# An attention layer fused with a top-2 expert layer: a ring of ten row buffers, an earlier expert table, and weights kept across the table's two halves

### Which function is being tuned?

```python
x = x + attn(layernorm(x))          # attn adds its own input once more
x = x + ffn(layernorm(x))

def attn(x):
    q, k, v = split(einsum('btd,ed->bte', rms_norm(x), w_qkv))
    q, k = rms_norm(q), rms_norm(k)
    w = exp(k); kv = cumsum(w * v, axis=1); w = cumsum(w, axis=1)
    y = sigmoid(q) * kv / (w + 1e-6)
    u, g = split(einsum('bte,fe->btf', y, w_swiglu))
    return x + einsum('btd,ed->bte', u * silu(g), w_out)

def ffn(h):                          # 8 experts, 2 of them for each token
    logits = h @ router_weight.T + router_bias
    topk = top_k(softmax(logits), 2)
    y = einsum('th,ehk->tek', h, weight) + bias
    return y[topk].sum()             # the two chosen experts, added
```

```
48: 234 458 287 347 63 186 393 336 179 213 30 143 319 325 346 39 166 472 249 47 166 328 43 177 341 19 88 150
56: 276 537 338 408 68 217 456 399 205 238 34 159 373 383 420 43 194 554 287 55 188 381 46 204 388 27 99 191
64: 305 617 380 476 81 255 520 459 232 287 42 183 412 446 480 48 228 620 334 63 203 427 52 225 454 30 110 223
```

### What was edited?

The ring XG gets ten buffers: two in a tensor of its own (XGA), five where they were, three in the space of XX (`gather(7)` waits for the last x1). The tables get a tensor of their own (`tab`). The early table is made from 48 token tiles (EB = 5, ET = 48) and fixes 18 expert tiles; it stands at iterations TT_I = 56 and IT_I = 57, and block 6 is routed by itself in iterations 60 to 62. Gathers 0 and 1 are issued at the end of iteration 62, and gt(0) and mm(0) stand inside the attention's end, with gl(0), xb(0) and ya(0). The late table is made one tile sooner, but the placements go three to a tile, and from tile 12 on GpSimd issues up to two gathers for one scatter until the ring is full. If there are more than 8 early runs, the last 8 are kept for the late half, whose tiles of these pairs come first. The biases lie two slots further on, so that the first eight loads wait for other buffers, and SP takes slot, flag and pair with shifts. The descriptor scratch of GpSimd's DMAs (`dynamic_dma_scratch_size`) goes from 16384, its default, to 8192 bytes a partition. The core of the diff:

```diff
-EARLY = 20
+EARLY = 18
-    EB = NB - 2
+    EB = NB - 3
+    ET = BLK * (EB + 1)
-        NXG = 5
-        XG = [B[:, at0 + n * ROW:at0 + (n + 1) * ROW] for n in range(NXG)]
+        XGA = sb("XGA", [128, 2 * ROW])
+        XG = [XGA[:, n * ROW:(n + 1) * ROW] for n in range(2)]
+        XG += [B[:, 20 * 512 + 32 + n * ROW:20 * 512 + 32 + (n + 1) * ROW] for n in range(5)]
+        XG += [B[:, 12 * 512 + n * ROW:12 * 512 + (n + 1) * ROW] for n in range(3)]
+        NXG = len(XG)
-        RM_I = [BLK * b + BLK - 1 + 7 for b in range(NB - 2)] + [BLK * EB + BLK - 1 + 6]
-        TT_I, IT_I = Z - 1, Z
-        RM_J, TT_J, IT_J = 5, 9, 11
+        RM_I = [BLK * b + BLK - 1 + 7 for b in range(NB - 1)]
+        RM_I[EB] -= 1
+        TT_I, IT_I = RM_I[EB] + 3, RM_I[EB] + 4
+        RM_J, TT_J, IT_J = 4, 8, 10
+        NEAR = IT_J + 2
 # sync_program, load_pair
-                    for name in (("TQ",), ("yl",), ("xx",), (), (), ("XT",), ("kv", "TW"), ("TKV",))[t]:
+                    for name in (("xx",), (), (), ("XT",), ("kv", "TW"), ("TKV",), ("TQ",), ("yl",))[t]:
-                e.dma_start(B[:, bass.ds(slot * 512, 512)], pbd[bass.ds(pair, 1), :].broadcast_to([128, H]),
+                e.dma_start(B[:, bass.ds(((slot + 2) & 7) * 512, 512)], pbd[bass.ds(pair, 1), :].broadcast_to([128, H]),
 # pool_program
-                for b in range(EB + 1):
+                for b in range(NB - 1):
                     if i > RM_I[b]:
-                        for _ in range(8 if b == EB else 4):
+                        for _ in range(4):
...
+                if i == Z - 1:
+                    gather(0)
+                    gather(1)
-            for J in range(NXG - 1):
+            for J in range(2, 5):
                 gather(J)
             yl(Z)
             x2n(Z - 1)
             x2n(Z)
+            while sent < BLK * (NB - 1):
+                place(sent)
+                sent += 1
+            asked_ids, asked = False, 5
             for J in range(1, NJ):
                 scatter(J - 1)
+                for _ in range(3):
+                    if sent < T and J > RM_J:
+                        place(sent)
+                        sent += 1
+                if sent == T and J > TT_J and not asked_ids:
                     read_ids(1)
-                if J + NXG - 2 < NJ:
-                    gather(J + NXG - 2)
+                    asked_ids = True
+                for _ in range(2):
+                    if asked < min(J + NXG, EARLY if J < NEAR else NJ):
+                        gather(asked)
+                        asked += 1
 # scalar_program
             hh(Z - 1)
+            a.wait_ge(s["rt"], tab_done[0])
+            xn(0)
             x2t(Z - 2)
+            gh(0)
             yh(Z)
...
 # vector_program
-                m = 1 if i < RM_I[EB] - 1 else 2 if i < RM_I[EB] else 4
+                if i == ET + BLK - 1 + 5:
+                    routing[0] = next_block()
+                m = 2 if RM_I[EB] - 1 <= i <= IT_I + 1 else 1
...
             scan(Z)
             hl(Z - 1)
+            gl(0)
             y_chain(Z)
...
-            side(4)
             lg(Z - 2)
             hl(Z)
-            gl(0)
             gl(1)
+            xb(0)
+            ya(0)
             x2l(Z - 1)
             x1(Z)
-            for J in range(NJ):
+            for J in range(1, NJ):
...
-                side(10)
+                side(12)
 # tensor_program
             pe_h(Z - 1)
+            gt(0)
             om(Z - 1)
             pe_r(Z - 2)
             pe_lt(Z - 3)
+            mm(0)
             gm(Z)
...
-    nc = bacc.Bacc("TRN2", target_bir_lowering=False, num_devices=1)
+    nc = bacc.Bacc("TRN2", target_bir_lowering=False, num_devices=1, dynamic_dma_scratch_size=8192)
```

More of the change, by code:

```diff
@@ L80, in build_program @@
         SU = [blk(26), blk(27)]
-        NXG = 5
-        at0 = 20 * 512 + 32
-        XG = [B[:, at0 + n * ROW:at0 + (n + 1) * ROW] for n in range(NXG)]
[L84 to L90, removed]
+        tab = sb("tab", [128, 3 * NJ + 256])
+        idx = tab[:, 0:NJ].bitcast(u32)
+        tc, tw = [tab[0:1, (1 + n) * NJ:(2 + n) * NJ].bitcast(i32) for n in range(2)]
+        idi = tab[0:LATE, 3 * NJ:3 * NJ + 128].bitcast(i32)
+        idf = tab[0:LATE, 3 * NJ + 128:3 * NJ + 256]
+        XGA = sb("XGA", [128, 2 * ROW])
[3 more added lines that the diff above has]
+        NXG = len(XG)
         XN = [blk(26), TH_]
@@ L251, in load_pair @@
                 code = e.value_load(tc[0:1, t:t + 1], min_val=0, max_val=NP * 16 - 1)
-                slot, new, pair = code % 8, (code // 8) % 2, code // 16
+                slot, new, pair = code & 7, (code >> 3) & 1, code >> 4
                 e.dma_start(Rf[:, bass.ds(slot * 4096, 4096)],
@@ L382, in place @@
                 p.indirect_dma_start(ixd, bass.IndirectOffsetOnAxis(ap=pot[:, t:t + 1], axis=0),
[L383 removed]
+                                     tok[:, t:t + 1], None).then_inc(dscat[t // (ET)], 16)
             def read_ids(late):
[L386 to L387 removed]
+                lo, nj = (ET, LATE) if late else (0, EARLY)
+                hi = T if late else ET
                 p.wait_ge(dscat[late], 16 * (hi - lo))
@@ L395, in gather @@
                     p.wait_ge(s["rt"], ids_made[0])
-                    for t in (BLK * (EB + 1) - 2, BLK * (EB + 1) - 1):
+                    for t in (ET - 2, ET - 1):
                         p.wait_ge(dx1st[t % 2], nth(t, 2))
+                if J == 2:
                     p.wait_ge(s["ua"], NU)
-                    p.wait_ge(s["ul"], NU)
+                if J == 7:
+                    p.wait_ge(s["x1"], T)
                 if J == EARLY:
@@ L601, in scalar_program @@
             hh(Z)
[L602 to L605, removed]
+            xn(1)
+            gh(1)
             x2t(Z - 1)
@@ L839, in table @@
                 ise, cume = early[:, 2:2 + NP], hold
-                nrun, big = early[:, 0:1], early[:, 1:2]
+                nrun, res, gone = early[:, 0:1], early[:, 1:2], rtmp[:, 231:232]
                 j0, nj = (EARLY, LATE) if late else (0, EARLY)
                 now = slice(j0, j0 + nj)
-                if not late:
-                    v.wait_ge(s["ul"], NU)
                 ready()
@@ L1013, in table @@
                     ready()
[L1014 to L1025, removed]
-                    v.tensor_scalar(newq[:, :], c, big, None, ALU.max).then_inc(s["rt"], 1)
+                    v.scalar_tensor_tensor(out=runq[:, :], in0=ge, scalar=5.0, in1=c,
+                                           op0=ALU.add, op1=ALU.add).then_inc(s["rt"], 1)
                     yield
@@ L1034, in early_block, with next_block @@
                 yield from table(0)
+            def next_block():
+                yield from route(EB + 1)
             v.memset(brc[:, :], 0.0).then_inc(s["setup"], 1)
@@ L1340, in tensor_program @@
             pe_lg(Z - 1)
-            for J in range(NJ):
-                if 1 < J + 1 < NJ:
+            for J in range(1, NJ):
+                if J + 1 < NJ:
                     gt(J + 1)
                 mm(J)
-                if J == 0:
+                if J == 1:
                     pe_r(Z)
                     pe_lt(Z - 1)
-                if J == 1:
+                if J == 2:
                     pe_lg(Z)
-                if J == 2:
+                if J == 3:
                     pe_lt(Z)
@@ L1357, in tensor_program @@
                     ids(1)
-        base = [24 * b for b in range(NB - 1)] + [24 * (NB - 2) + 25 + 41]
+        base = [24 * b for b in range(EB + 1)] + [24 * EB + 25 + 40, 24 * EB + 25 + 40 + 24]
         marks_made = [n + 20 for n in base]
-        ranks_read = [n + (22 if b >= EB else 21) for b, n in enumerate(base)]
-        placed = [n + (25 if b >= EB else 24) for b, n in enumerate(base)]
+        ranks_read = [n + (22 if b in (EB, NB - 1) else 21) for b, n in enumerate(base)]
+        placed = [n + (25 if b in (EB, NB - 1) else 24) for b, n in enumerate(base)]
         rows_made = [placed[EB] + 27, placed[NB - 1] + 33]
```

56 lines of the change are left out of this document (29 added, 27 removed).

### What does the profiler show before the change?

The page is one execution under the profiler, slowest core; times in us unless marked ns, Lnnn a source line. Parts: engine busy times, 40 slices in busy tenths (PEclk is TensorE's granted clock), DMA queues, the critical chain, the costliest instruction groups (busy, mean ns, idle before and its releaser), DMA issues. The chain is left out here.

```text
span 1821.2 us, 27290 instructions
## 1 busy us (share of the span) xinstructions
PE 1660.9 (91%) x8218; PEld 1343.9 (74%) x8218; DVE 1182.8 (65%) x2351; ACT 572.9 (31%) x1070; POOL 988.4 (54%) x1309
## 2 busy tenths in 40 slices
PE   4999999999999999999999999999876677888777
PEld 3788888888888888888878888887755565666555
DVE  5677767777777777777777778678755344444333
ACT  3233333333333333333333333332222222223222
POOL 2446556765675666567656665764424444344343
PEclk8999999999999999999999999999987889899888
DMA  5023322332233323323333233232057987557785
GB/s 204 15 76 102 105 93 99 123 128 94 96 126 105 116 95 128 104 94 117 129 104 116 93 122 135 93 117 78 30 200 258 317 286 262 176 179 269 271 285 185
DMA packets 135497, 260.66 MB, mean 143 GB/s; under 512 B 17608, under 2 KB 18386, under 8 KB 135355
## 3 DMA queue, kind: packets, MB, share of 16 engines
q1 hardware_dynamic: 118554, 224.71, 35.5%
q0 software_dynamic: 16800, 34.21, 5.6%
HBM read 299.50 MB, written 101.11 MB: 220 GB/s over the span
## 5 line engine op out<-in xcount | busy, mean ns | idle before, releaser
L677 DVE RECIPROCAL B<-B 128x512 f32<-128x512 f32 x64 | 214.6, 3353 | 2.2
L412 POOL DMA_INDIRECT out_dram<-B x91 | 92.6, 1018 | 227.1 <-DVE B L751 213.0
L645 DVE TENSOR_TENSOR F<-pX,F 128x512 fp32r<-128x512 f32 x64 | 44.3, 692 | 196.4 <-ACT F L480 196.4
L329 POOL TENSOR_SCALAR sa<-ss 128x1 f32<-128x1 f32 x128 | 26.9, 210 | 258.8 <-ACT B L495 258.4
L343 POOL TENSOR_TENSOR F<-B,F 128x512 fp32r<-128x512 f32 x64 | 82.5, 1289 | 134.4 <-ACT F L519 134.4
L369 POOL TENSOR_TENSOR B<-B 128x512 f32<-128x512 f32 x112 | 142.4, 1292 | 0.0
L374 POOL TENSOR_TENSOR R<-B,R 128x512 fp32r<-128x512 f32 x112 | 142.3, 1291 | 0.0
L562 ACT ACTIVATE B<-B 128x512 f32<-128x512 f32 x91 | 73.8, 811 | 173.7 <-DMA B<-x_scratch,B 173.6
L1149 PE MATMUL pK<-R,F 128*128 128x512 f32 x256 | 107.2, 419 | 12.5 <-DVE B L665 10.6
L1149 PE MATMUL pG<-R,F 128*128 128x512 f32 x256 | 107.7, 421 | 7.9 <-POOL F L343 7.9
L407 POOL DMA_INDIRECT B<-x_scratch,B x91 | 94.9, 1043 | 31.7 <-issue 27.9
(11 more groups left out here) (220 smaller groups left out, 4729.7 us busy)
## 6 DMA issues: line engine op xcount, KB each, us to landing
R<-pair_weights SPq DMA_DIRECT2D x91, 2048.0 KB
pair_weights<-R SPq DMA_DIRECT2D x112, 512.0 KB, 3.1
B<-in_wm SPq DMA_DIRECT2D x112, 256.0 KB
B<-pair_biases SPq DMA_DIRECT2D x91, 256.0 KB
x_scratch<-B SPq DMA_DIRECT2D x64, 264.0 KB, 2.1
B<-in_x SPq DMA_DIRECT2D x64, 256.0 KB
B<-in_wm SPq DMA_DIRECT2D x7, 1024.0 KB
B<-x_scratch,B POOLq DMA_INDIRECT x91
```

The costliest lines, as they stand in the source:

```text
L412: p.indirect_dma_start(od, bass.IndirectOffsetOnAxis(ap=idx[:, J:J + 1], axis=0), YO[J % 3], None, bounds_check=T * 128 - 1, oob_is_err=Fa ...
L645: v.tensor_tensor(fr(1)[0], pX[:, :], fr(0)[1], ALU.subtract).then_inc(s["xl"], 1)
L677: v.reciprocal(DD, DD).then_inc(s["rec"], 1)
```

### How long did it take before?

| what | us |
|---|---|
| median of 3 runs | 1814.38 |
| lowest and highest run | 1811.29, 1823.56 |
| the profiled execution | 1823.09 |
| its span in the profile | 1821.2 |
| mean granted TensorE clock | 0.96 of full |
| PE busy | 1660.9 (91% of the span) |
| DVE busy | 1182.8 (65%) |
| POOL busy | 988.4 (54%) |
| ACT busy | 572.9 (31%) |

### What happened to the run time?

The edit saved 6.4% of the run time.

The kernel with the change takes **1702.4 us** (median of four runs, 1701.4 to 1706.4) beside 1819.0 for the kernel before on the same chip (1811.3 to 1826.0): ratio 0.936, 95% interval 0.932 to 0.941. The span of the profiled execution is 1700.6 us in place of 1821.2, the mean granted clock 0.985 in place of 0.96. The forecast was 1693.

What follows compares the result with a forecast made beforehand. Attention bound by TensorE, expert tiles by the 14.8 us scatter-gather turn; with the deeper ring, PE, then DMA. Terms -1-26-94 = -121 give span 1700, profiled 1702, less 8.7: 1693 us; range 1655 to 1740.

Steps and rivals of the forecast that it cites:

- Up to add 1: Attention's end to expert tile 1's final add: add 1 at 1363 us, -1 us, bounds -12 to +6.
- Iterations 53 to 58 will lose the same: Attention iterations 53 to 58: early-table steps moved there cost VectorE about 4 us, as at iterations 60 to 62 before.
- Tiles 1 to 18: Expert tiles from add 1 to add 18: 78 us in place of 104.4, -26 us, bounds 68 to 92.
- The 5 us for loads 14 to 17: Tiles 1 to 18: weight loads of tiles 14 to 17 add 5 us to the 73 summed by tile.
- Tiles 18 to 90: Expert tiles, add 18 to add 90: 252 us in place of 345.9, -94 us, bounds 235 to 272.
- The 347 GB/s: DMA rate assumed from product 32 on: 67.7 MB take 195 us, where PE wants 186.
- B: DMA at 321 GB/s or output-ring landings of 10 us bound tiles 18 to 90: total 1713 to 1736; chance 0.17.
- just hidden: Output ring, three deep: buffer free 7.4 to 9.5 us after an add, within three tiles, 9.6 us.
- A: PE alone bounds the expert tiles, DMA absorbing unevenness: stage 3 235, stage 2 72, total 1670 us; chance 0.12.
- C: GpSimd's issue bounds tiles 18 to 90, held by bias adds: 3.35 us a tile, total 1704; chance 0.06.
- D: Halved descriptor scratch limits indirect transfers: with two in flight 7.5 us a tile, about 2040 us; chance 0.02.
- E: Gathers still land late, behind loads; gain only from six fewer loads: 1773 to 1814 us; chance 0.03.

### Why was the prediction right, and where its terms weren't?

The forecast for the whole was 9.4 us (0.6%) low, inside its range, and the mechanism is the one forecast: the late gathers went with the ring, PE at full clock bounds most of the stage, and DMA comes next. The span was forecast at 1700 and is 1700.6, and that closeness is luck: the stages' errors cancel (+2.3, +7.5, -8.4, and -0.9 behind add 90). Nearly all of the 9.4 are the 8.7 by which the profiled execution of before stood above its median: I took them off, and the change's execution has no such distance (1702.44, median 1702.4). The 1814.4 of three runs was itself a low one, for the later medians of before were 1817 to 1819. In the ratio the forecast was -6.7%, the result -6.4%.

- *Up to add 1* (-1 forecast, +1.3 measured). y_chain(63) came 9.8 us behind the product before it, forecast 10 to 10.4: right. "Iterations 53 to 58 will lose the same" 4 us was the wrong step. From y_chain(50) to (58) 9 us were lost (171.1, before 162.0), and 12.6 when the change ran again. Moving VectorE's steps earlier put them beside GpSimd's unit sums, and there a step of 0.2 us costs 1.2. The rows chosen had these steps without such neighbours, but the trace of before had the price: a step that elsewhere takes 0.2 to 0.3 us, beside `yl`,

```profile
1241.16 1.29 POOL L343 TENSOR_TENSOR F<-B,F 128x512 fp32r<-128x512 f32 x1 [2.58 <-ACT F L519]
```

```profile
1241.38 1.15 DVE L795 TENSOR_TENSOR rtmp<-revf,rtmp 128x64 f32<-128x64 f32 x1
```

  The load of product 0 (6.9 us of wait) was not foreseen either: SP's order puts it behind the last attention stores. The stall for the placements in iteration 63 went, as forecast.
- *Tiles 1 to 18* (78 forecast, 85.9 measured). Tile 2 took 6.0 us (5), tiles 3 to 7 29.9 (26.5), tile 9 8.3 (3.5, the output ring), tile 10 11.5 (9, the ids), tile 11 4.5 (3.2). The 5 us for loads 14 to 17 weren't needed: those tiles ran at 3.2, because the waits at 9 and 10 had given the loads time. The kernels with the ids later show the other side of it: what tile 10 gives up, tile 17 partly asks for.
- *Tiles 18 to 90* (252 forecast, 243.6 measured). Tiles 18 to 32 took 45.0 us; 15 x 3.25 = 49 counted one tile too many, since from add 18 to add 32 there are 14. From add 32 to add 90 it was 198.6 against 195 + 8: 12.6 us over PE's 186, in single stalls from tile 65 on, of which PE's waits for loads are 9.7 (2.5 for pK, 5.0 for pQ, 2.2 for pV). The 347 GB/s of the earlier trace rows were no ceiling: from 1600 to 1650 us it was 383. Nor were they the most before, as the prediction took them (and 0.86 to 0.89 as the most share over 50 us, for *B*). A stretch 12 us earlier has

```profile
1428.00:1456.00 28.00, 20.63 (x75) 15.70 (x76) 10.42 (x17) 7.35 (x11) 8.44 (x8) 0.76 1.00 373
```

  and at 373 GB/s the 67.7 MB are 182 us, under PE's need: an estimate from that row would have left PE's 186 and the unevenness. The bytes were right: 66.7 MB from 1500 us on by the table of stretches, 67.7 forecast.
- *Kept weights.* The prediction put no price of their own on them, but counted 20 loads in place of 28 in its DMA sum. The kernel that loads all 28 takes as long from tile 18 to 90: the missing loads are those of the first eight late runs, ahead of product 40, where DMA had time.
- *The output ring* was called "just hidden": right from tile 18 on (0.9 us of wait in all), wrong at tile 9. The scatter of tile 6, which frees its buffer, stood behind the placements in GpSimd's list: it was issued 5 us after add 6, not 1.5, and the add of tile 9 waited until 12 us after that issue.
- *A* (1670) fell by tiles 1 to 18, 14 us over its 72, and by the stalls from tile 65 on; for tiles 18 to 90 it was as near as the forecast (243.6, between its 235 and 252). *B* fell by the DMA rate and tiles at 3.2. *C* fell: no tile between 18 and 57 took over 3.3 us, and the issues kept their 1.03 us. The lock of the Trainium skill (SBUF — State Buffer, Who interferes with whom) did not reach the issues of transfers, where I had applied it. It bears on the unit sums, whose passes read SBUF themselves, and there I had not looked for it: the trace agrees with it, with 1.2 us for 0.18. *D* did not come, at 8192 nor at 4096 bytes; with some four transfers in flight no run shows what number would fit. *E* fell with the wait for gathers.

With five buffers the change would have given 1%. Of its 117 us the ring is 94 by that run, 83 of them between tiles 18 and 90. Beside the deep ring, keeping weights and tile 0 inside the attention added nothing that can be measured. The earlier table and the order of the placements have no run of their own.

### What carries over to other kernels?

Where a gather may only be asked once a buffer is free, count how many tiles ahead of its use it is asked, times the pace of the engine that should bound, and compare it with the whole turn from the add that frees the buffer to the add that uses it, not with the landing alone. Four tiles ahead are 12.8 us here: more than the 6 to 8 us of a landing, less than the turn of 14.8, and the ring set the pace. Six ahead are 19.2. Beyond the turn further buffers bring little (five to seven gave 87 us, seven to ten at most 7, with intervals that overlap). Cut DMA bytes in the stretch where DMA is full, not on the sum: loads that fell into an idle stretch cost nothing. Before small VectorE steps are moved, look what GpSimd does at the new place. And two waits in one place have to be taken away together, as with the load and gl(0).

### What did the runs show of the hardware that was not expected?

Single steps of VectorE that otherwise take 0.15 to 0.3 us took 1.15 to 1.24 us beside GpSimd's 1.29 us elementwise passes over SBUF, and ended as a pass of GpSimd ended. This held for a bf16 add and for a tensor_scalar of 28 columns with one SBUF input; a scan of 224 columns took 1.65 us for 0.62. It did not hold for a reduction over 224 elements in the same stretch (line 836: 0.59 us with and without), nor for tensor_scalar steps of one column (lines 972 and 975: 0.15 us each beside a pass). The Trainium skill (SBUF — State Buffer, Who interferes with whom) draws the same line between the first and the reduction: an operation with two SBUF inputs can be held by GpSimd, and so can tensor_scalar in its two-port modes, but a reduction never on trn2. The trace agrees in this; the size of it, a wait until the pass ends for a step a seventh as long, is what these rows add. DMA of one core held 383 GB/s over 50 us at a share of 1.02, where the kernel before had 373 over 28 us at 1.00. And 4096 bytes of descriptor scratch carried some four indirect transfers in flight (an estimate from the issues, 1.6 us apart, and the landing after 6.1) at the same pace as 8192.
